# A third bank in the ring between TensorE and VectorE during attention, with the query projections moved to other banks

## The edit

The ring gets a third bank for all entries ahead of the first up product; from there on it has two again. The bank that was `pre` becomes that third bank (and later one of the two output banks, as before). The transposed tokens and query projections of batch 0 go to a bank of `acc`, those of batch 1 to a bank of `sring`, those of batches 2 and 3 to `post`. Waits are added for these sharings: the first scores wait for the projections of batch 1 to be drained, the transpositions of batch 2 for the bias, and the first output projection for the queries of batch 3. In `STEP`, the pieces of batch 2 move one step later, those of batch 3 at most one earlier, and the bias from step 6 to step 1.

```diff
-    "t1": [None, None, 2, 12], "xnt": [None, None, 1, 12], "q": [None, None, 3, 14],
-    "qh": [None, None, 2, 12], "ql": [None, None, 4, 14],
+    "t1": [None, None, 3, 11], "xnt": [None, None, 2, 11], "q": [None, None, 4, 13],
+    "qh": [None, None, 3, 12], "ql": [None, None, 5, 13],
...
-    "wo": [0], "bo": [1], "bias": [6],
+    "wo": [0], "bo": [1], "bias": [1],
...
+RING = 3
+
+def ring_bank(n):
+    return n % RING if n < DRAIN[("up", 0)] else (n - DRAIN[("up", 0)]) % 2
+
+def ring_before(n):
+    return max([m for m in range(n) if ring_bank(m) == ring_bank(n)], default=None)
...
-        dring = [ps("dring0"), ps("dring1")]
+        dring = [ps(f"dring{i}") for i in range(RING)]
...
-        pre = ps("pre")
         post = ps("post")
-        rw_bank, y_bank = acc[0], [pre, acc[1]]
+        rw_bank, y_bank = acc[0], [dring[2], acc[1]]
+        pre = [acc[1], sring[0], post, post]
...
             def drained_bank(use):
                 n = DRAIN[use]
-                if n >= 2:
-                    pe.wait_ge(drained, n - 1)
-                return dring[n % 2]
+                if ring_before(n) is not None:
+                    pe.wait_ge(drained, ring_before(n) + 1)
+                return dring[ring_bank(n)]
 
             def t1(b):
                 pe.wait_ge(xn_ready, NT * (b + 1))
                 if b == 1:
-                    pe.wait_ge(xnt_ready, 1)
+                    pe.wait_ge(q0l_ready, 1)
+                if b == 2:
+                    pe.wait_ge(bias_ready, 1)
...
-                    last = pe.transpose(pre[:, P * t:P * t + P], XN[:, b % 2, t], ID[:])
+                    last = pe.transpose(pre[b][:, P * t:P * t + P], XN[:, b % 2, t], ID[:])
...
-                pe.matmul(pre[:], WQ[:], XNT[:, b % 2], start=True, stop=True).then_inc(q_done, 1)
+                pe.matmul(pre[b][:], WQ[:], XNT[:, b % 2], start=True, stop=True).then_inc(q_done, 1)
...
             def project(b):
                 pe.wait_ge(at_ready, 2 * b + 2)
+                if b == 0:
+                    pe.wait_ge(qh_ready, B - 1)
+                    pe.wait_ge(ql_ready, B - 1)
...
                 if k == 0 and b == 0:
                     pe.wait_ge(wffn_ready, 5)
+                    pe.wait_ge(drained, DRAIN[("up", 0)])
...
+                    if now == 0:
+                        pe.wait_ge(ql_ready, 1)
```

More of the change, by code:

```diff
@@ L466, in xnt @@
                     act.wait_ge(q_done, 1)
-                act.activation(XNT[:, b % 2], pre[:], ACT.Copy).then_inc(xnt_ready, 1)
+                act.activation(XNT[:, b % 2], pre[b][:], ACT.Copy).then_inc(xnt_ready, 1)
             def qh(b):
@@ L472, in qh @@
                     act.wait_ge(d_q[b - 2], 16 * TERMS * G)
-                act.activation(QH[:, b % 2], pre[:], ACT.Identity, bias=BQ[:]).then_inc(qh_ready, 1)
+                act.activation(QH[:, b % 2], pre[b][:], ACT.Identity, bias=BQ[:]).then_inc(qh_ready, 1)
             def first_context(pair):
@@ L553, in first_rows @@
                 act.activation(QX[KR:KR + MR, 0, :, P * t:P * t + P],
-                               dring[DRAIN[("mt", 0)] % 2][MR * t:MR * t + MR, 0:P].unsqueeze(1).to_broadcast([MR, G, P]), ACT.Copy).then_inc(m0_ready, 1)
+                               dring[ring_bank(DRAIN[("mt", 0)])][MR * t:MR * t + MR, 0:P].unsqueeze(1).to_broadcast([MR, G, P]), ACT.Copy).then_inc(m0_ready, 1)
             for t in range(NT // 2):
@@ L626, in ql @@
                     v.wait_ge(d_q[b - 2], 16 * TERMS * G)
-                v.scalar_tensor_tensor(QL[:, b % 2], pre[:], BQ[:], QH[:, b % 2].bitcast(F32), ALU.add, ALU.subtract).then_inc(ql_ready, 1)
+                v.scalar_tensor_tensor(QL[:, b % 2], pre[b][:], BQ[:], QH[:, b % 2].bitcast(F32), ALU.add, ALU.subtract).then_inc(ql_ready, 1)
             def first_queries(g):
@@ L637, in full @@
                 v.wait_ge(filled, DRAIN[use] + 1)
-                return dring[DRAIN[use] % 2]
+                return dring[ring_bank(DRAIN[use])]
             def keys_k(b):
```

## What the kernel has to compute

```python
x = x + tanh(g_xattn[0]) * attention(layernorm(x), ctx, mask)   # 16 heads of 8
x = x + tanh(g_ffn[0]) * ffn(layernorm(x))                      # 8 experts, top 2, and a shared one
def attention(q_input, kv, mask):
    q, k, v = q_input @ W_Q + b_Q, kv @ W_K + b_K, kv @ W_V + b_V      # by heads
    sim = where(mask, neg_inf, q @ k.T / sqrt(8))
    return softmax(sim) @ v @ W_O + b_O
def ffn(x):
    top_v, top_i = top_k(x @ Wr + expert_bias, 2)
    rw = scatter(softmax(top_v), top_i)
    out = sum_e rw[e] * ((silu(x @ Wg[e]) * (x @ Wu[e])) @ Wd[e])
    return out + (silu(x @ Sg) * (x @ Su)) @ Sd
```

## Where the time went without the edit

| | |
|---|---|
| median of 3 runs | 179.99 us (178.8 to 182.02) |
| the profiled execution's own time | 178.32 us |
| its span | 176.5 us |
| TensorE matmul busy | 148.1 us, 84% |
| VectorE busy | 132.2 us, 75% |
| ScalarE busy | 72.3 us, 41% |
| GpSimd busy | 41.3 us, 23% |

### Its profile

One profiled execution on the slowest core, in us unless ns is written; L12 is line 12 of the kernel. 1 busy time (PEld: TensorE's weight loads), 2 busy tenths in 40 slices (PEclk: granted clock), 3 DMA queues, 4 the chain that ended last, 5 costly groups with the idle time before them and its releaser, 6 DMA issues.

```text
span 176.5 us, 2308 instructions
## 1 busy us (share of the span) xinstructions
PE 148.1 (84%) x714; PEld 106.4 (60%) x714; DVE 132.2 (75%) x364; ACT 72.3 (41%) x122; POOL 41.3 (23%) x63
## 2 busy tenths in 40 slices
PE   0079968289999299988999799999989989999993
PEld 0055734167576166645556356567868869878883
DVE  4886888786487977794799866736999996986561
ACT  3134799520535425674451647491221221222120
POOL 7529853414003700050040205200002020200000
PEclk9999995556999999999999999999999999999999
DMA  3890224000043200143000010000000010010011
GB/s 109 245 194 2 31 59 104 15 4 0 0 104 87 49 0 4 47 103 87 2 2 0 19 45 0 0 0 0 0 4 2 0 59 4 0 59 2 0 63 59
DMA packets 9451, 6.90 MB, mean 39 GB/s; under 512 B 3979, under 2 KB 7359, under 8 KB 9439
## 3 DMA queue, kind: packets, MB, share of 16 engines
q1 hardware_dynamic: 8719, 6.48, 14.1%
q0 software_dynamic: 288, 0.14, 0.6%
q10 hardware_dynamic: 432, 0.13, 0.3%
HBM read 2.55 MB, written 1.05 MB: 20 GB/s over the span
## 4 chain that ended last, share of the span: by engine, by line
PE 53%; DVE 34%; issue 6%; ACT 2%; DMA 2%; POOL 1%; DVEq 0%
PE acc L1020 12%; DVE MX L664 7%; PE dring L1056 5%; PE sring L1056 5%; PE dring L985 4%; PE sring L1003 4%; DVE XN L618 4%; PE dring L973 3%; PE acc L1098 3%; PE pre L1098 3%; DVE ST L601 2%; DVE AR L856 2%; DVE RD L707 2%; DMA X<-in_x 2%; PE acc L1074 2%
## 5 line engine op out<-in xcount | busy, mean ns | idle before, releaser
L1020 PE MATMUL acc<-PROB,VBD 128*128 128x512 f32 (+1 forms) x80 | 41.5, 599 | 0.0
L1003 PE MATMUL sring<-QX,KX 128*128 128x512 f32 (+1 forms) x48 | 32.9, 713 | 1.5 <-DVE QX L683 1.5
L664 DVE TENSOR_REDUCE MX<-dring 128x6 f32<-128x462 f32 (+1 forms) x48 | 26.2, 580 | 9.5 <-PE dring L985 9.1
L512 ACT ACTIVATE PROB<-sring 128x512 f32<-128x512 f32 (+1 forms) x40 | 23.4, 594 | 23.9 <-PE sring L1003 23.8
L563 ACT ACTIVATE XNT<-sring 128x512 f32<-128x512 f32 x20 | 12.0, 598 | 37.8 <-PE sring L1056 37.8
L985 PEld LDWEIGHTS dring<-KX,QX 96*128 96x128 f32 x80 | 15.3, 221 | 10.8 <-DVE MX L664 6.6
L985 PE MATMUL dring<-KX,QX 96*128 96x308 f32 (+1 forms) x80 | 20.1, 354 | 2.0 <-DVE MX L664 1.6
L1003 PEld LDWEIGHTS sring<-QX,KX 128*128 128x128 f32 (+1 forms) x48 | 9.3, 197 | 13.2 <-issue 8.6
L442 POOL TENSOR_TENSOR EX<-EULER,DM 128x4 f32<-128x4 f32 x4 | 4.0, 1007 | 49.8 <-DVE DM L761 49.8
L856 DVE TENSOR_TENSOR AR<-XNT,acc 128x512 f32<-128x512 f32 x16 | 11.0, 686 | 5.0 <-PE acc L1074 4.8
L369 POOL TENSOR_SCALAR VE<-MV 128x4 f32<-128x4 f32 x8 | 1.9, 232 | 54.7 <-DVE MV L604 54.7
(11 more groups left out here) (156 smaller groups left out, 291.5 us busy)
## 6 DMA issues: line engine op xcount, KB each, us to landing
QX<-QH SPq DMA_DIRECT2D x24, 64.0 KB, 2.0
X<-in_x SPq DMA_DIRECT2D x4, 256.0 KB, 4.6
QX<-QL SPq DMA_DIRECT2D x12, 64.0 KB, 2.0
QX<-MT SPq DMA_DIRECT2D x12, 64.0 KB, 2.1
out<-XN SPq DMA_DIRECT2D x3, 256.0 KB, 2.0
WGU<-in_L_ffn_Wg SPq DMA_DIRECT2D x1, 256.0 KB, 5.7
WGU<-in_L_ffn_Wu SPq DMA_DIRECT2D x1, 256.0 KB, 6.0
WD<-in_L_ffn_Wd SPq DMA_DIRECT2D x1, 256.0 KB, 3.1
```

The lines of the kernel that those rows point to most:

```text
L512: act.activation(PROB[0:rows, n % PR], sring[n % 2][0:rows, :], ACT.Exp, scale=DH ** -0.5).then_inc(exp_ready, 1)
L664: v.tensor_reduce(MX[:, b, n // 3, h0:h1], bank[:, 0:(h1 - h0) * LK].rearrange("p (h k) -> p h k", k=LK), AX.X, ALU.max).then_inc(drained, 1)
L1003: last = pe.matmul(sring[n % 2][0:rows, :], KX[:, b % QB, at:at + rows], QX[:, b % QB, g], start=(k == 0), stop=(k == len(parts) - 1))
L1020: last = pe.matmul(acc[(2 * b + half) % 2][:], VBD[0:rows, b % QB, c, half], PROB[0:rows, n % PR], start=(c == 0), stop=(c == NC - 1))
```

## On the chip

The edit saved 3.3% of the run time.

The changed kernel takes 174.0 us (median of 4, 173.64 to 174.58). The kernel before, timed beside it, takes 180.65 us (median of 4, 178.8 to 182.02). The ratio is 0.967, interval 0.958 to 0.976, so it is clearly faster, by 3.3% (the ratio leaves out executions that took over 1.5% longer than the fastest of their kernel, here the one of 182.02 us). The profiled execution took 173.65 us, its span is 171.6 us.

A forecast was written before the change was run, and what follows sets the result against it. The prediction took TensorE as the main limit, alternating with waits for ring banks when VectorE falls behind. Gains of 0.6, 0.4, 1.2 and 0.8 us sum to 3.0 us, giving 177.0 us, range 174.0 to 180.0.

The forecast's parts named there:

- the path to the other side: Second step and queue before the first weighted sums, at half clock: gain eaten, about 1 us added, 181 us.
- The prologue: Ring waits of TensorE at the first maxima, 1.6 us in four waits: 0.6 us expected back, as reductions fill VectorE.
- The short wait of the second step: Wait of TensorE for a ring bank at a value product, 0.6 us: 0.4 us expected back.
- The moved steps: Transpositions and query projections were to keep their place within a step or so; added waits concern banks long drained.
- The feared stop of VectorE for the bias product: Second step: the earlier bias makes VectorE stop for TensorE's bias product behind two maxima; part of a route to 181 us.
- The long wait: Ring wait of 3.5 us at a value product, behind four normalisations of the last batch: about 1.2 us moves into it.
- The rest of attention: TensorE's idle time in 50 to 60, 60 to 70 and 90 to 100 us: 0.8 us counted as gain.
- smaller indirect gaps: TensorE idle 1.89 us in 50 to 60, 1.61 in 60 to 70, 1.35 in 90 to 100: 0.8 us counted.
- The feed-forward part: Stage behind attention: keeps two banks and gains nothing.

## Looking back

### Why the prediction had the direction and half of the size

**The main cause.** The third bank is the cause. With the bank taken out again and everything else of the change kept, the kernel was as slow as before at each clock it ran at: 178.0 us in its one execution at 0.950, where the kernel before took 178.2 to 178.5, and 181.7 to 182.2 us in three at 0.924, where the kernel before took 181.5 to 182.3. With the third bank from the first scores on alone it took 175.6 us, and the full change took 174.0 us against 180.65. No kernel with two banks in the attention steps and no added matmuls ran in less than 177.8 us (38 executions), and none with three took more than 175.8 us (12 executions). What the bank removes is TensorE's wait for VectorE to drain one of two banks: 4.1 us of such waits at the value products before, none in the trace after.

**The size.** The prediction was 177.0 us from 179.99, a gain of 3.0 us within 174.0 to 180.0, most likely within 2%. The gain was 6.65 us by medians (6.0 us against the 179.99). The 174.0 us are on the very bound of the range, so it is luck that they are inside, and the likeliest class was the wrong one. Against the executions of the kernel before at the same clock of 0.950 (178.2 to 178.5 us, the changed kernel 174.4 to 174.6) the gain is about 3.9 us. With idle-time matmuls that hold the clock up in the first 58 us of both kernels it is 3.2 us (176.8 against 173.6). So about half of the gain by medians is there at a matched clock, and the rest goes with the clock. Neither match is clean: the mean clock is partly an outcome of the kernel, and the added matmuls also give the kernel before the 1.7 us that the bank saves ahead of the first scores.

In the two profiled executions (mean clocks 0.950 and 0.960) the changed kernel was 4.83 us ahead at the end of attention: 0.23 us already at the first maxima, which no ring wait explains, 1.71 us from there to the first scores, 2.04 us from these to the normalisations of the last batch, and 0.85 us behind. The forecast for the three stretches was 0.6, 0.4 and 1.2 + 0.8 us. Its first two terms were too small, the last two together too large, and these misses partly cancelled.

**The missing term: the clock.** The sum had none for the clock; it came up only as something that would make the path to the other side dearer. TensorE's granted clock fell to 1.2 GHz while its first maxima ran with gaps (busy for 1.10 of the 2 us from 23 to 25 us before, 1.25 after), at 25.8 us before and 25.2 us after, and came back to 2.4 GHz at 42.8 us before and 38.8 us after. TensorE had then worked with few gaps since the first scores (busy for 7.33 of 7.95 us before, 5.84 of 5.89 after). Over all executions the kernel before had mean clocks from 0.924 to 0.952 and took 182.3 down to 178.2 us, and the four of the changed kernel had 0.950 to 0.960. With matmuls added in the gaps of the kernel before, the clock stayed at 1.00 from 20 to 50 us and the time went from 181.7 to 176.8 us. The same matmuls took the changed kernel only from 174.0 to 173.6 us. The Trainium skill, "TensorE: Matmul & The Clock Gate", section "What's actually happening", puts it as "the default state is throttled, and activity releases the throttle"; the traces agree, with the clock at 1.00 in those 30 us with the added matmuls and at half for 17.1 us without.

**The prologue, ahead of the first scores, forecast 0.6 us.** Mis-sized by a factor of almost three. From the first maxima to the first scores TensorE took 13.28 us in each of the three traces with two banks in this stretch, and 11.57 us in each of the three with three banks: 1.71 us. With matmuls added in the gaps, which keep the clock up, two banks took 11.58 us as well, so the saving was seen only with the clock at half. The first transposed maxima came 2.6 us earlier and the first scores 1.9 us. Two things were not seen. VectorE's two operations that negate and split the maxima took 1.96 us before, both beside GpSimd operations, and 0.97 us after, the first of them ahead of these. And ScalarE was not free: it still copied its third indicator until 31.7 us, so the first scores waited 2.2 us for it and 0.6 us of the lead were lost. At the end this part is worth 1 to 2 us: the full change against the bank in the steps alone, 174.5 against about 175.6 us at the clock of 0.951 and 173.6 against 175.6 at 0.960. With the bank in the prologue alone the kernel took 179.2 us, no faster than before, as its clock never exceeded 0.941.

**The short wait of the second step, forecast 0.4 us.** Mis-sized by a factor of three to four. With the bank in the steps alone, the moves kept, and the clock at half for 17.1 us as before, the first weighted sum came 2.0 us earlier relative to the first scores (7.15 us behind them against 9.18), and 1.8 us were left at the normalisations of the last batch (20.49 us behind the scores against 22.31). With matmuls that keep the clock up in both, it was 1.3 us (19.79 against 21.10). How much the bank brings without the moves is less clear: with three banks throughout and batch 2 moved back it was 1.5 us (20.82 us), but there the clock came back earlier. The forecast counted the 0.6 us wait that the profile names. But in the trace before it is one link in a loop: TensorE writes the value product late, VectorE masks it late and then normalises tokens late, and TensorE transposes them late ahead of the weighted sum, at half clock.

**The moved steps, forecast as neutral.** Half right. With two banks the moves are worth nothing (178.0 against 178.2 to 178.5 us at the same clock). With three banks the later step of batch 2 is worth a good 1 us: with the transpositions and projection of batch 2 one step earlier again the kernel took 175.4 us, and the transposition waited 0.9 us for its tokens ahead of the first weighted sum. The feared stop of VectorE for the bias product did not come: in the trace after it takes up the bias without an idle time of its own, right behind the maxima, at 37.70 us.

**The long wait, forecast 1.2 us.** Right in the mechanism, and near in size. The normalisations of the last batch still take 3.59 us, and TensorE does 3.21 us of work in the five microseconds from their start instead of 1.50, so 1.7 us of work moved into the gap. Not all of it stayed. The lead of the changed kernel grew from 3.98 us at their start to 4.83 us at the end of attention, and that of the kernel with the bank in the steps alone from 1.94 to 3.06 us. Before, TensorE waited in it for the four normalisations, which took 3.85 us with GpSimd busy from 56.95 to 60.66 us; four of the same size took 1.11 us at 41.99 us with GpSimd idle. Whether moving GpSimd's work away from them would shorten them was not tried.

**The rest of attention, forecast 0.8 us.** Wrong, and by a double count. The "smaller indirect gaps" of 1.89 us in 50 to 60 us and 1.61 us in 60 to 70 us are together the 3.50 us of the long wait, from 58.11 to 61.61 us, which the forecast had already priced. The growth of the lead above holds all that was won behind the normalisations. The other gaps did not shrink: from 62 to 123 us TensorE idled 3.45 us before, and in about the same work after, from 58 to 118 us, 4.19 us. There it waits for VectorE's layer norm, its scaled outputs and its negated maxima, not for a bank: 1.6 us against 1.2 for the normalised tokens, 0.8 against 0.2 for the outputs. The feed-forward part gained nothing, as forecast: the lead was 4.83 us at its start and 4.9 us at the end.

### What to carry to other kernels

Where a producer fills and a consumer drains a ring in fixed order, the wait that the profile names at one entry is not the price of a missing bank. Follow what the late entry delays on the consumer and back. Before adding up idle time by stretches, check on the timeline that no gap is counted twice. Ask of each gap on TensorE whether closing it also changes how long the clock stays at half, and compare executions at the same granted clock before taking a median for the effect. Counting from a common event close ahead of the change takes out what differs earlier: here the first scores, counted from the first maxima, agreed within 0.01 us between runs of the same kind. And judge a moved step together with the change that removes its neighbour's wait: here the moves were worth nothing alone, and one of them about 1 us with the third bank.

### What the runs showed of the hardware

The same program took 178.2 to 182.3 us on the same chip, in groups that follow its mean granted clock: 0.950, 0.942, 0.933 and 0.924. With the third bank in the prologue alone, the clock was at half for 23.9 us in the profiled execution, against 17.1 before; but it was 23.9 us too in the one with two banks throughout and the moves kept. In these two the first maxima started at 22.20 and 22.39 us, in the other four without added matmuls at 21.34 to 21.57 us. Which executions draw which clock, and why, was not settled.

A small VectorE operation of 128 x 64 with two SBUF inputs took 0.23 us with GpSimd idle. In three traces it started 0.1 us behind a two-input GpSimd operation of 128 x 640, took 1.24 us and ended 0.1 us behind it. Started 0.1 us behind a GpSimd operation with one large input it took 0.76 or 0.77 us, and 0.9 us behind the start of that same operation 0.22 us. Four normalisations of 128 x 128 took 3.3 to 3.9 us where GpSimd worked beside them, and 1.1 us at 41.99 us before, with GpSimd idle.
